# Reordering the start of a decoder layer: the first pair's rotations, the keys' chain, the first loads and the gates

## The diff under test

In the context room the second tile of x is loaded ahead of the context and the later tiles one place sooner, so that five of them stand ahead of the keys' weights. The scaling of cos stands behind tile 5 in ScalarE's list, that of sin behind tile 7, the gates' exponentials behind tile 6; TensorE turns the gates ahead of the last two products of the keys; ScalarE copies the turned gates ahead of the second half of the keys, and VectorE finishes the gates ahead of tile 7's low part. In the attention room VectorE does all four of the first pair's rotation products right behind the variance, and the rest of the keys' chain between the values' low parts; ScalarE takes the keys' second root behind the values. The same work is done, in another order.

```diff
--- before.py
+++ after.py
@@ -223,15 +223,16 @@
 
             load_x(0)
             sp.dma_start(ident[:, :], io["ident"]).then_inc(s_id, 16)
+            load_x(1)
             sp.dma_start(ctx[:, :, :], io["ctx"].rearrange("(t p) d -> p t d", p=P)).then_inc(s_ctx, 16)
-            load_x(1)
+            load_x(2)
             weights(wvc, "wvT", s_wvc)
-            load_x(2)
+            load_x(3)
             weights(wg, "wgT", s_wg)
             sp.dma_start(gb[:, :], io["gbias"].partition_broadcast(P)).then_inc(s_wg, 16)
-            load_x(3)
+            load_x(4)
             weights(wk, "wkT", s_wk)
-            for t in range(4, QT):
+            for t in range(5, QT):
                 load_x(t)
             sp.dma_start(cos, io["cos"]).then_inc(s_cs, 16)
             sp.dma_start(sin, io["sin"]).then_inc(s_cs, 16)
@@ -300,19 +301,21 @@
                     weight_high(t - 3, (wq, wv)[t - 3])
                 if t == 4:
                     value(0)
+                if t == 5:
+                    act.wait_ge(s_cs, 32)
+                    act.activation(cos, cos, ACT.Copy, scale=scl[:, 0:1]).then_inc(s_tab, 1)
+                if t == 7:
+                    act.activation(sin, sin, ACT.Copy, scale=scl[:, 0:1]).then_inc(s_tab, 1)
                 if t == 6:
+                    for c in range(CT):
+                        act.wait_ge(s_g1, c + 1)
+                        act.activation(gt2[:, c, :], gt[:, c, :], ACT.Exp, scale=-1.0).then_inc(s_g2, 1)
                     value(1)
             key(0)
             for c in range(CT):
-                act.wait_ge(s_g1, c + 1)
-                act.activation(gt2[:, c, :], gt[:, c, :], ACT.Exp, scale=-1.0).then_inc(s_g2, 1)
-            act.wait_ge(s_cs, 32)
-            act.activation(cos, cos, ACT.Copy, scale=scl[:, 0:1]).then_inc(s_tab, 1)
-            act.activation(sin, sin, ACT.Copy, scale=scl[:, 0:1]).then_inc(s_tab, 1)
-            key(1)
-            for c in range(CT):
                 act.wait_ge(s_gT, c + 1)
                 act.activation(gT[:, c * P:(c + 1) * P], pT[c][0:2 * XH, 0:P], ACT.Copy).then_inc(s_gc, 1)
+            key(1)
 
         @block.tensor
         def _(pe):
@@ -373,10 +376,11 @@
             key(0, 2, 4)
             key(1, 0, 1)
             turn_x(7)
-            key(1, 1, 4)
+            key(1, 1, 3)
             for c in range(CT):
                 pe.wait_ge(s_g3, c + 1)
                 pe.transpose(pT[c][0:2 * XH, 0:P], gt[:, c, :], ident[:, :]).then_inc(s_gT, 1)
+            key(1, 3, 4)
 
         @block.vector
         def _(dve):
@@ -415,11 +419,11 @@
                     for c in range(CT):
                         dve.wait_ge(s_G, c + 1)
                         dve.tensor_tensor(gt[:, c, :], (pG, pV[1])[c][:, 0:2 * XH], gb[:, :], ALU.add).then_inc(s_g1, 1)
-            low(QT - 1)
             for c in range(CT):
                 dve.wait_ge(s_g2, c + 1)
                 ch.step(dve.tensor_scalar(gt2[:, c, :], gt2[:, c, :], 1.0, None, ALU.add))
                 dve.reciprocal(gt[:, c, :], gt2[:, c, :]).then_inc(s_g3, 1)
+            low(QT - 1)
 
 
 def attention_phase(nc, io, dram, scan, early):
@@ -1107,11 +1111,11 @@
 
             key_root(0)
             rope_high(0, 0)
-            key_root(1)
             rope_high(0, 1)
             high(pieces[0])
             for j in range(4):
                 v_high(0, j)
+            key_root(1)
             for u in range(U + 6):
                 if values_turn(u - 1) is not None:
                     out_low(values_turn(u - 1))
@@ -1239,17 +1243,16 @@
                 dve.tensor_tensor(ot[:, k % 4, :], O[0:HD, 0:2 * P], otmp[:, :], ALU.add).then_inc(s_ofree, 1)
 
             key_variance()
-            rope_mult(0, 0)
+            for j in range(4):
+                rope_mult(0, j)
+            v_low(0, 0)
             key_norm()
-            rope_mult(0, 1)
+            v_low(0, 1)
             key_affine()
-            rope_mult(0, 2)
+            v_low(0, 2)
             key_length()
-            rope_mult(0, 3)
-            v_low(0, 0)
+            v_low(0, 3)
             key_unit()
-            for j in range(1, 4):
-                v_low(0, j)
             for u in range(U + 6):
                 k = values_turn(u - 1)
                 if k is not None and k % 2 == 0:
```

## The computation

```python
x = x + attn(layernorm(x))                    # qkv = xn @ W_qkv; q, k = rotary(q), rotary(k)
# cross-attention, keys and gates from the context (4 x 64 tokens):
k = (ctx @ Wk.T).reshape(B, 64, 16, 32)
v = (ctx @ Wv.T)
k = layernorm(k, gk, bk)                      # over the 32 of a head
k = k / max(norm(k), 1e-12)
beta  = sigmoid(ctx @ Wbeta.T + bbeta)
alpha = sigmoid(ctx @ Walpha.T + balpha)
# scan over the context: M = M - alpha * (M k) k^T + beta * v k^T
```

## Baseline

| what | value |
|---|---|
| median of 3 runs (lowest to highest) | 2909.26 us (2907.06 to 2912.66) |
| the profiled execution: its time, its span | 2911.44 us, 2909.7 us |
| busy share of the span: PE, DVE, ACT, POOL | 93%, 68%, 57%, 51% |
| PE busy in 0 to 42 us, 42 to 80, 80 to 200 | 25.45, 31.08, 114.10 us |
| granted clock in the same three | 0.96, 0.91, 0.99 |
| DMA share in the same three | 0.51, 0.60, 0.57 |
| first PE, DVE and SP instructions of the attention room | 42.17, 42.17, 42.13 us |
| last of the first pair's four products ends | 55.04 us |
| keys' affine step on DVE (two operations) | 51.88 to 55.33 us |

### Its profile

How to read it: one execution, slowest core, us unless ns; L and a number is a source line. 1 busy time by engine, 2 the same in 40 slices (tenths; PEclk the granted TensorE clock), 3 DMA queues, 4 the chain that set the end, 5 groups by cost and what they waited for, 6 DMA issues and landing times. The chain is left out here.

```text
span 2909.7 us, 49612 instructions
## 1 busy us (share of the span) xinstructions
PE 2708.3 (93%) x15887; PEld 2276.5 (78%) x15887; DVE 1984.9 (68%) x3712; ACT 1670.3 (57%) x3195; POOL 1493.4 (51%) x1681
## 2 busy tenths in 40 slices
PE   7999989999899999899998599999949999999997
PEld 5788878888788888788887477877838888888886
DVE  6667776777666777666767678878846665666555
ACT  3566656666656666566666333333326776666765
POOL 3566745766556666565556234444324444444444
PEclk9999999999999999999999799999969999999999
DMA  5745443545443545343535544544334434444432
GB/s 144 132 99 123 107 119 81 121 104 122 113 101 83 130 99 120 97 106 85 114 75 135 157 132 142 149 129 151 105 118 101 99 63 96 99 100 98 97 58 51
DMA packets 193080, 316.73 MB, mean 109 GB/s; under 512 B 60960, under 2 KB 106944, under 8 KB 189824
## 3 DMA queue, kind: packets, MB, share of 16 engines
q1 hardware_dynamic: 147856, 214.88, 30.9%
q0 software_dynamic: 43952, 97.46, 13.3%
q10 hardware_dynamic: 1088, 2.11, 0.2%
HBM read 244.36 MB, written 75.17 MB: 110 GB/s over the span
## 5 line engine op out<-in xcount | busy, mean ns | idle before, releaser
L1096 ACT ACTIVATE a_pt<-a_PT 128x512 fp32r<-128x512 f32 (+3 forms) x768 | 350.0, 490 | 483.9 <-PE a_PT L962 482.9
L1224 DVE TENSOR_TENSOR a_pt<-a_PT,a_pt 128x512 fp32r<-128x512 f32 (+3 forms) x768 | 401.5, 550 | 184.1 <-ACT a_pt L1096 180.8
L1215 DVE TENSOR_REDUCE a_nmax<-a_S 128x1 f32<-128x1024 f32 (+7 forms) x512 | 384.2, 750 | 83.6 <-PE a_S L951 78.3
L1085 ACT ACTIVATE a_pb<-a_S,a_nmax 128x1024 f32<-128x1024 f32 (+7 forms) x512 | 380.1, 742 | 29.8 <-DVE a_nmax L1215 26.4
L962 PE MATMUL a_PT<-early_ident,a_pb 128*128 128x128 f32 x2304 | 343.0, 276 | 42.9 <-DVE a_pt L1224 41.7
L979 PE MATMUL a_O<-a_pt,a_v 128*128 128x256 f32 (+1 forms) x2560 | 353.0, 285 | 16.3 <-DVE a_xt L1202 15.4
L2194 DVE TENSOR_TENSOR e_w<-early_stage,e_w 128x1024 fp32r<-128x1024 f32 x238 | 280.8, 1220 | 121.3 <-ACT e_w L2144 121.2
L979 PEld LDWEIGHTS a_O<-a_pt,a_v 128*128 128x128 f32 x2560 | 324.7, 193 | 23.6 <-DVE a_xt L1202 22.6
L962 PEld LDWEIGHTS a_PT<-early_ident,a_pb 128*128 128x128 f32 x2304 | 269.6, 141 | 88.0 <-issue 42.2
L949 PE MATMUL a_S<-a_kh,a_qs 128*128 128x512 f32 (+3 forms) x768 | 285.6, 372 | 6.6 <-DMA a_kl<-a_rot 4.8
L893 PE MATMUL a_Z<-early_xT,early_wq 128*128 128x512 f32 x512 | 238.7, 466 | 23.3 <-DVE early_stage L1190 13.2
(11 more groups left out here) (309 smaller groups left out, 7035.7 us busy)
## 6 DMA issues: line engine op xcount, KB each, us to landing
a_qs<-a_rot SPq DMA_DIRECT2D x256, 128.0 KB, 2.4
a_kh<-a_rot SPq DMA_DIRECT2D x256, 128.0 KB, 2.4
a_kl<-a_rot SPq DMA_DIRECT2D x256, 128.0 KB, 2.4
e_rows<-scr_hs SPq DMA_DIRECT2D x40, 516.0 KB
scr_attT<-a_ot SPq DMA_DIRECT2D x256, 64.0 KB, 2.2
m_att<-scr_attT SPq DMA_DIRECT2D x32, 512.0 KB
m_rb<-scr_rinv SPq DMA_DIRECT2D x64, 256.0 KB
early_stage<-in_wqk POOLq DMA_DIRECT2D x31, 512.0 KB
```

The costliest lines, as they stand in the source:

```text
L1085: act.activation(pb[u % 2][:, 0:cols], S[u % 2][:, 0:cols], ACT.Exp, bias=nmax[:, u % GU:u % GU + 1], scale=1.0, accum_out=rsum[:, b % 2, ...
L1096: act.activation(pt[u % 2][:, 0, 4 * s:4 * s + m, (qt % 2) * P:(qt % 2 + 1) * P], PT[(k + s) % 2][:, 0:m * P].rearrange("p (k q) -> p k q" ...
L1215: dve.tensor_reduce(nmax[:, u % GU:u % GU + 1], S[u % 2][:, 0:cols], AXX, ALU.max, negate=True).then_inc(s_nb, 1)
L1224: dve.tensor_tensor(pt[u % 2][:, 1, 4 * s:4 * s + m, q], PT[(k + s) % 2][:, 0:m * P].rearrange("p (k q) -> p k q", k=m), pt[u % 2][:, 0, 4 ...
```

## Timing with the edit

The kernel needs nearly the same time, 0.26% less.

The changed kernel took 2903.28 us (median of 13 runs, 2898.75 to 2907.84), the kernel before in the same rounds 2910.41 us (13 runs, 2907.06 to 2917.14): ratio 0.9974, 95% interval 0.9967 to 0.9982. By the ratio that is 7.6 us less (0.0026 x 2910), between 5.2 and 9.6; the two medians differ by 7.1. The profiled execution of the changed kernel took 2907.84 us, the slowest of its 13, with a span of 2906.1 us.

The account below looks back on a forecast made before the run. The start, the first 80 us, was taken to delay TensorE's dense work, which carries any gain to the end. Context room 2.9 + 1.5, about 4.4 us, plus attention room 3 gave about 7.4 us less: 2901.8 us, range 2897 to 2907.

Parts of the forecast that it names:

- Nothing behind the first 80 us would give the gain back: Behind the first 80 of 2909 us no order changes and TensorE runs at over nine tenths, so the gain carries through.
- The tail of the context room, 2.9 us by taking ScalarE's work off the end: Context room's end: ScalarE's work moves into gaps between tiles, gates' copies end near 36.6 instead of 39.53; 2.9 us.
- The loads' order, another 1.5 us in that room: Context room's start: tile 4 of x ahead of wk comes earlier, keys' products then wait for wk; 1 to 2 us.
- The rotations, 3 us: Attention room's start: four rotations in a row let GpSimd's additions start near 50.8 and finish its parts sooner; 3 us.
- One sum of the forecast: GpSimd in the attention room: second piece ready near 56.1, some 10.5 us of work, ending near 62.6 to 64.7.
- The steps that normalise the context's keys have 5.6 us of slack before they are missed: Attention room: the keys' chain runs among the values, with 5.6 us of slack before it is missed.
- The forecast way to a slower kernel: Attention room: the chain's second root holds ScalarE some 8 us ahead of the first exponentials; 2917 us; slower by over 0.2%: 0.03.

## Afterwards

### Why the prediction was right

The change is worth 7.6 us (5.2 to 9.6), and 7.4 were forecast. That they meet within 0.2 us is in part luck: of the three terms of the sum, those of 2.9 us (the room's end) and 3 us (the rotations) came out a little larger, and the third, 1.5 us for the order of the loads, was not seen. The cause is two stretches ahead of TensorE's dense work, each of which became shorter by nearly the same amount in every execution that had its edits as they stand in the change: the end of the context room, 3.3 us (5.71 us from the keys' last product to the next room in the four executions with the old order, 2.3 to 2.6 with the new), and the first pair's rotated parts, 3.6 us (ready 23.9 to 24.1 us after the room's start with the old order, 20.2 to 20.7 with the new). Together 6.9 us. Run alone, the context room's edits took 3.5 us off (ratio 0.9988, 0.9978 to 0.9997) and the attention room's 3.2 (0.9989, 0.9979 to 0.9999): both are faster than the kernel before, but by how much is known to 3 us only.

**Nothing behind the first 80 us would give the gain back: held, with a detour.** The first scores came 10.05 us earlier in the profiled execution, the ninth row maximum 7.0, for there VectorE waits for the first tile of the next batch's x, 5.55 us instead of 2.49. I took this for a gain lost in the Sync queue, where that tile's fetch stands behind the loads that stack the rotated parts and behind eight loads for the scan. The end time does not bear this out: with the tile fetched ahead of the scan's loads in both kernels the wait vanished, and the change was worth 4.7 to 6.0 us, not 10. In the trace the fetch was issued 6.0 us earlier than before (94.46 to 88.49), and not 7.7 like the keys' store ahead of it (82.68 to 74.91), since the eight loads between them took 10.33 us to issue instead of 8.56. Whether that has to do with the change stays open.

**The tail of the context room, 2.9 us by taking ScalarE's work off the end: right in mechanism, a little small.** It measured 3.3 us. ScalarE's copy of the gates ended 3.1 us behind the keys' last product and ends 0.34 us ahead of it now, and the store of the gates, which the room waits for, is issued right behind that copy; the next room starts 2.6 to 2.9 us after its issue in all eight executions.

**The loads' order, another 1.5 us in that room: this step missed.** It was argued that VectorE's wait of 3.04 us for the fifth tile would shrink, limited by the keys' weights. The wait moved to the sixth tile (3.67 us), and the kernel with the loads' order alone took 1.0000 of the time before (0.9989 to 1.0011). The sum of that room looked right, 4.67 us in the profiled execution against 4.4 forecast, because the room's start itself varies: from 39.76 to 42.17 us in four executions with the old gates' order, from 34.57 to 37.50 in four with the new. Their means differ by 4.6 us; whether the 1.3 us beyond the tail are more than scatter stays open.

**The rotations, 3 us: right, and somewhat more.** 3.75 us in the profiled pair, 3.6 in the mean. The forecast had both reasons, the earlier products (the first addition at 50.8 against 52.12, 1.4 us earlier from the room's start in fact) and a VectorE that is mostly idle beside GpSimd; the second is the larger. GpSimd's first two operations took 2.13 and 2.25 us while VectorE did the keys' affine step, whose inputs both lie in SBUF, and 1.29 and 1.30 when VectorE was idle or multiplied out of PSUM. The mechanism is shown by the kernel in which all four products stayed early and only the norm and affine steps were put beside GpSimd's second piece: its two operations went from 1.30 to 2.28 and 2.26 us, and the last part came 2.4 us later, 2.1 of them in the piece itself. The time of that kernel was 2904.19 us, 0.9 above the changed kernel's and within the noise, so that only the trace shows this cost.

The Trainium skill, "SBUF — State Buffer", section "Who interferes with whom", says that a VectorE instruction with two inputs in SBUF contends with a GpSimd instruction that reads SBUF; the traces agree, with 1.29 against 2.28 us on GpSimd and 1.22 against 2.20 us on VectorE. The Trainium skill says in the section "Summary: rules for kernel authors" of the same page that the one that starts second waits for the other to end. In the rows side by side each instruction takes 2.1 to 2.3 us, a little under the 2.5 us of the two alone one after the other. A single pair of the changed kernel agrees more plainly, POOL's row and then DVE's:

```profile
57.62 2.40 POOL L788 TENSOR_TENSOR early_wq<-early_stage,early_wq 128x1024 fp32r<-128x1024 f32 x1
```

```profile
58.03 3.07 DVE L1158 TENSOR_TENSOR scan_keys<-scan_keys,a_rT 128x1024 f32<-128x1024 f32 x1
```

GpSimd started first and took its usual 2.4 us; VectorE's step, 1.23 us alone, took 3.07 and ended 1.08 us after GpSimd's.

One sum of the forecast does not come out as it was written. It had the second piece ready for GpSimd at 56.1 us and counted 10.5 us of additions and subtractions from there, which leads to 66.6 and to no gain, not to the 62.6 to 64.7 that it gave. The 10.5 us fit the work of both pieces (10.3 us in the changed kernel). The piece was ready at 56.26 by the clock of the kernel before (51.59 + 4.67), as forecast; it took 5.8 us, and the last part was done at 62.33.

**The steps that normalise the context's keys have 5.6 us of slack before they are missed: no harm seen.** They ended at 69.66 us instead of 70.10 (32.2 us after the room's start instead of 27.9), and the keys' store, for which they are needed, went out only at 74.91, when the Sync queue was through with the stacking loads: 5.25 us are left. In the kernel before the store went out at 82.68, so that the slack there was 12.6 us by this measure. The forecast way to a slower kernel, the square root for the keys' length holding ScalarE by 8 us ahead of the first exponentials, did not come: the root ran at 67.36 and the exponentials' table was in at 68.89, 3.4 us before it was needed.

### What to carry to other kernels

At a barrier between rooms, look for what ends last there and move whatever does not depend on the last product (table loads, scalings, small activations) into the engine's gaps before: that gain was nearly the same in each execution (3.1 to 3.4 us). When a chain on GpSimd is on the path, count the VectorE steps beside it, not only those ahead of it: moving them away shortened the rotated parts by more than the earlier start did (2.2 against 1.4 us in the traces). Moving one load forward in a row of loads moved the hole to the next one here; time it alone before it is credited. Judge starts by several executions, for here one room's start varied by 2.4 and by 2.9 us between executions with the same gates' order.

### What the runs showed of the hardware

Two engines' instructions side by side took nearly twice their time in a repeatable way: GpSimd's first 128x512 subtraction and addition took 2.13 and 2.25 to 2.27 us in all four executions in which the affine step ran beside them, and 1.28 to 1.30 us in the four without. VectorE paid as well: the normalising step (128x512, one tensor input) took 0.55 us alone and 2.43 us when GpSimd's 2.34 us subtraction had started 0.19 us ahead of it.

The landing of loads varied between executions: from the first stacking load's issue to the first row maximum it took 13.3 to 15.6 us in eight executions, and the wait for the x tile behind them between 0.30 and 5.55 us in six.
